# A scan's input product on GpSimd, and a small mean product one slot later

## The diff under test

The product du of delta and u for the next batch leaves VectorE's `pre_delta` in slot 13 and becomes `pre_du` on GpSimd, in the same slot, behind that slot's state product and ahead of its scatter. It waits for delta, and for the last reader of its buffer. The product for the first batch runs on GpSimd ahead of the loop. The two small products m of the second norm of the batch before (`post_shift`), which stood on GpSimd behind the state product of slot 8, ahead of two scatters, now stand behind that of slot 9.

```diff
+            def pre_du(b, p):
+                pool.wait_ge(S["delta_ready"], b + 1)
+                if not early(b, 2):
+                    pool.wait_ge(S["dbu_ready"], (b - 1) * NS)
+                nc.gpsimd.tensor_tensor(du[:, p].rearrange("p h l -> p (h l)"), delta[:, p],
+                                        xs[:, p].rearrange("p h l -> p (h l)"), ALU.mult
+                                        ).then_inc(S["du_ready"], 1)
...
-                    if n == 8 and not early(b, 1):
+                    if n == 9 and not early(b, 1):
                         post_shift(b - 1)
                     if n == 11 and not late(b, 2):
                         pre_shift(b + 2, p)
+                    if n == 13 and not late(b, 1):
+                        pre_du(b + 1, 1 - p)
...
             pre_shift(1, 1)
+            pre_du(0, 0)
             pool.wait_ge(S["turned"], CHUNKS)
...
                 nc.vector.scalar_tensor_tensor(delta[:, p], zt[:], 0.0, az[:], ALU.max, ALU.add
                                                ).then_inc(S["delta_ready"], 1)
-                dve.wait_ge(S["delta_ready"], b + 1)
-                nc.vector.tensor_tensor(du[:, p].rearrange("p h l -> p (h l)"), delta[:, p],
-                                        xs[:, p].rearrange("p h l -> p (h l)"), ALU.mult
-                                        ).then_inc(S["du_ready"], 1)
```

## The program it belongs to

```python
xs = silu(causal_conv(layer_norm(x) @ in_proj_w))          # u
delta = softplus(dr @ dt_proj_w + dt_proj_b)
deltaA  = exp(einsum('bld,dn->bldn', delta, A))
deltaBu = einsum('bld,bln,bld->bldn', delta, B, u)
h = dA * h + dBu                                           # step by step over l, for 16 states n
y = einsum('bdn,bn->bd', h, Ct) + u * D
x = x + layernorm((y * silu(res)) @ out_proj_w + residual)
x = x + layernorm(experts(layernorm(x)))                   # top 4 of 16, routed
```

## Where the time went without the edit

| | before |
|---|---|
| time, median of 3 runs | 1741.92 us (1737.24 to 1745.84) |
| profiled execution | 1744.99 us |
| its span | 1742.9 us |
| TensorE busy | 1442.0 us (83%) |
| VectorE busy | 1466.3 us (84%) |
| GpSimd busy | 1222.2 us (70%) |
| ScalarE busy | 1063.4 us (61%) |
| states times C on GpSimd, 256 products | 604.7 us, 2364 ns each |
| scan on VectorE, 256 | 585.0 us, 2285 ns each |
| input product pD on VectorE, 256 | 313.8 us, 1226 ns each |

### One profiled run, no edit

The page is one execution under the profiler, slowest core; times in us unless marked ns, Lnnn a source line. Parts: engine busy times, 40 slices in busy tenths (PEclk is TensorE's granted clock), DMA queues, the critical chain, the costliest instruction groups (busy, mean ns, idle before and its releaser), DMA issues. The chain is left out here.

```text
span 1742.9 us, 27420 instructions
## 1 busy us (share of the span) xinstructions
PE 1442.0 (83%) x7081; PEld 833.8 (48%) x7081; DVE 1466.3 (84%) x2122; ACT 1063.4 (61%) x2135; POOL 1222.2 (70%) x1044
## 2 busy tenths in 40 slices
PE   3688889888888898898888878772499999999966
PEld 1333334333333343343333333331399989999822
DVE  3799999999998999999999999895377777777747
ACT  2765765765766657668667576454366666766601
POOL 3165588888887888788888877887476767677700
PEclk9699999999998999999999999996699999999989
DMA  6122222232332222322322223124244444434387
GB/s 73 56 74 72 74 87 104 90 109 78 106 110 80 87 104 90 109 100 88 112 81 102 84 82 108 69 80 130 84 118 119 115 114 119 122 112 119 98 289 265
DMA packets 139304, 183.52 MB, mean 105 GB/s; under 512 B 47683, under 2 KB 113999, under 8 KB 130966
## 3 DMA queue, kind: packets, MB, share of 16 engines
q1 hardware_dynamic: 108054, 133.75, 24.7%
q0 software_dynamic: 21504, 42.26, 7.1%
q10 hardware_dynamic: 9600, 5.79, 1.1%
HBM read 127.21 MB, written 56.60 MB: 105 GB/s over the span
## 5 line engine op out<-in xcount | busy, mean ns | idle before, releaser
L759 POOL TENSOR_TENSOR hc<-hs_wd,cs_bd 128x1024 f32<-128x1024 f32 x256 | 604.7, 2364 | 92.6 <-DVE hs_wd L930 75.5
L930 DVE TENSOR_TENSOR_SCAN hs_wd<-dA,pD 128x1024 f32<-128x1024 f32 x256 | 585.0, 2285 | 7.8
L1247 PE MATMUL pY<-hc,ident 128*128 128x512 f32 x1024 | 505.3, 612 | 3.9 <-POOL hc L759 3.1
L1491 POOL DMA_INDIRECT expert_out<-yo,xr x288 | 288.2, 1001 | 128.1 <-issue 97.7
L919 DVE TENSOR_TENSOR pD<-du,pB 128x1024 f32<-128x1024 f32 x256 | 313.8, 1226 | 31.8 <-PE pB L1238 10.7
L809 POOL DMA_INDIRECT expert_rows<-rows,slu x224 | 236.7, 1057 | 79.7 <-issue 35.5
L1247 PEld LDWEIGHTS pY<-hc,ident 128*128 128x128 f32 x1024 | 198.0, 197 | 194.1 <-issue 180.9
L569 ACT ACTIVATE dA<-delta,a_neg 128x512 f32<-128x512 f32 x256 | 182.8, 714 | 135.5 <-DVE hs_wd L930 86.9
L1552 DVE TENSOR_SCALAR ut<-pU,bu 128x256 f32<-128x256 f32 x288 | 126.4, 479 | 111.0 <-PE pU L1620 110.5
L1238 PE MATMUL pB<-bcs,sel 96*128 96x512 bf16 x256 | 102.5, 401 | 95.5 <-DVE pD L919 95.1
L572 ACT ACTIVATE dA<-delta,a_neg 128x511 f32<-128x511 f32 x256 | 180.9, 707 | 0.0
(11 more groups left out here) (215 smaller groups left out, 2007.9 us busy)
## 6 DMA issues: line engine op xcount, KB each, us to landing
cs_bd<-c_rows SPq DMA_DIRECT2D x64, 1024.0 KB, 4.6
xr<-expert_rows SPq DMA_DIRECT2D x144, 194.0 KB
yk<-expert_out SPq DMA_DIRECT2D x16, 1024.0 KB, 8.7
expert_out<-yo,xr POOLq DMA_INDIRECT x288
xa<-in_L_attn_x_dram SPq DMA_DIRECT2D x16, 256.0 KB, 2.8
xb<-in_L_attn_x_dram SPq DMA_DIRECT2D x16, 256.0 KB, 3.3
x_mid<-x1s SPq DMA_DIRECT2D x16, 256.0 KB, 2.4
xm<-x_mid SPq DMA_DIRECT2D x16, 256.0 KB, 6.2
```

The lines of the kernel that those rows point to most:

```text
L759: nc.gpsimd.tensor_tensor(hc[:, n % RING].rearrange("p (h l) -> p h l", h=HALF), hs[:, n % RING].rearrange("p (h l) -> p h l", h=HALF), cs ...
L930: nc.vector.tensor_tensor_scan(hs[:, n % RING], dA[:, n % RING], pD[:], 0.0, ALU.mult, ALU.add).then_inc(S["h_done"], 1)
L1247: last = mm(pY[:, h * L:(h + 1) * L], ident[:], hc[:, n % RING, h * L:(h + 1) * L], start=(n == 0), stop=(n == NS - 1))
L1491: nc.gpsimd.indirect_dma_start(yk_d, bass.IndirectOffsetOnAxis(ap=ids[:, u, sx, ID:ID + 1], axis=0), yo[:, u % 4, sx, :], None, bounds_che ...
```

## Measured

The edit hardly moved the run time (-0.36%).

Over 20 runs of each kernel the median was 1739.0 us before and 1733.86 us after, ratio 0.9964 with a 95% interval of 0.9946 to 0.9982: faster by 0.36%, 5 to 6 us. The forecast was 1725.5 us; 18.3 us were to come out of VectorE's path, and about a third of that arrived.

A forecast was written before the change was run, and what follows sets the result against it. VectorE was taken to bound the scan stage, at 68.10 - 1.22 = 66.88 us a batch; 15 x 1.22 = 18.3 us saved, less about 2 us for late du or logits and the first product, gave 1725.5 us (1718 to 1738).

The forecast's parts named there:

- VectorE set the pace: Scan stage: VectorE bounds each batch, 68.10 us between x1s, falling to 66.88 us without the 1.22 us product du.
- GpSimd kept up: Scan stage: with du (2.37 us) added and the 1.60 us wait removed, GpSimd needs 66.35 us, just below VectorE's 66.88.
- du came in time: Slot 13: du on GpSimd would be ready near 760.5, when the drive that reads it would start; tight in this batch.
- all of it lies on the path: VectorE, between slot 13 and the next batch's first drive: all 1.22 us of du counts, 15 x 1.22 = 18.3 us.
- should give back the 1.60 us: GpSimd before m: placing m later removes its 1.60 us wait for ScalarE's reciprocal deviation in each batch.
- What was feared of the later m: Slot 13: later m delays VectorE's logits some 1.5 us a batch; with GpSimd at 67.95 us, about 1760 us; slower: 0.09.

## Looking back

### Why the gain came to a third of the forecast

**The main cause.** The change made the operation before the moved one slower. Delta, the factor from which the moved product du is made, stays on VectorE and reads two tensors in SBUF. In 12 of 14 batches it ran beside GpSimd's state product (states times C) of slot 13 and was held: it ended about 1.1 us behind that product and took 3.1 to 3.65 us for 1.22 us of work. This hold is called the blocking below. With GpSimd's order in slot 13 turned round, so that it makes du first and its state product behind it, delta took 1.22 us in every batch and the kernel 1718.5 us, against 1733.9 us for the change as made. This is shown by the run: same work, another order, 15 us.

**Right: VectorE set the pace, GpSimd kept up, and du came in time.** The forecast had VectorE need 66.88 us for a batch. In a batch without the blocking, and without a fall of TensorE's clock (below), it took 66.3 to 66.7 us. GpSimd was not the limit: the order that makes it wait longer was the faster one. In the loop VectorE never waited for du, which was ready 2.4 to 4.5 us ahead of the product that reads it.

**Wrong: "all of it lies on the path", 18.3 us.** The product taken out was priced by its row (1.22 us), and its neighbour was taken to stay as it was. The mis-sized term is delta: 1.22 us in the sum, 3.31 us by its median after. Of some 17 us taken out in 14 batches, 11.6 us went there, since the kernel before paid 13.8 us for such meetings and the kernel after 25.4 us. That the kernel before already paid could be read from its trace: some delta and du had taken 3.3 to 4.1 us, and in the tile's view the longest stood beside the median. The one batch that the forecast was read from, of 68.10 us, had no such meeting; the mean of 14 batches was 69.7 us.

**Wrong: the later m "should give back the 1.60 us", as pure gain.** The forecast counted GpSimd's wait before the small mean products m, 1.60 us in the batch it read (the shortest of the 14 full batches; 3.2 to 3.9 us in the others), as time to be won. Taking it away won VectorE nothing. The wait had made GpSimd late, so that in about half of the batches scatters, and not a state product, stood beside delta and du. With m alone moved the kernel took 1764.3 us, 23 us more than the kernel before in the same set of runs (1741.5 us), and delta was long in nearly every batch; with du alone moved it took 1721.1 us. What was feared of the later m, that it would hold up the logits that VectorE wants by 1.5 us a batch, did not happen: VectorE's wait for them went from 14.9 to 15.4 us in all.

**What stood behind it.** Delta had been held for 25.4 us in all, and 1733.9 less that is about 1708 us; with delta free the kernel took 1718.5 us. In 13 of its 14 batches TensorE's granted clock fell to 0.50 (1.2 GHz instead of 2.4) for 3.4 us, beginning 1.1 to 2.3 us behind 1.77 us of idle time in which TensorE had waited for ScalarE, and VectorE then waited 1.15 us or so for the rows of B that TensorE spreads. With that idle time filled by two matmuls whose result nobody reads the clock stayed up and the kernel took 1701.7 us. So the worth of moving du was hidden by two events: the blocking, which decided the measured outcome, and the clock. Batches without blocking and without a wait of 1 us or more for the rows of B took 67.5 to 68.2 us with du on VectorE (the kernel before with its state product held back) and 66.3 to 66.7 us with du on GpSimd, which agrees with the 1.22 us forecast; the kernel before with the idle time filled as well was not run.

The blocking is what the Trainium skill says on its page "SBUF — State Buffer", sections "Who interferes with whom" and "Summary: rules for kernel authors": a VectorE instruction with two SBUF inputs contends with a GpSimd instruction that reads SBUF, and the second to be issued waits until the first has finished. The traces here agree with one exception. Of the 15 deltas made inside the loop of the kernel after, 13 began while a state product was under way and ended 1.08 to 1.10 us after its end, and one that began 0.80 us ahead of the product took 1.22 us. The exception began 0.20 us ahead of the product, while a scatter of GpSimd was still under way, and was held all the same (3.65 us). The clock agrees with the Trainium skill's page "TensorE: Matmul & The Clock Gate", Part 1, by which the throttled state is the default and activity releases it: here it fell behind idle time and stayed up when that was filled.

### What to carry to other kernels

Before work is moved between VectorE and GpSimd, look at the shortest, median and longest time of each operation beside it, not at the mean: two lengths for one shape mean that it meets something, and a change of order decides how often. A wait on an engine that is not the bottleneck may be what keeps it out of another's way. When the first limit is removed, look at once for what then waits, TensorE's granted clock behind short idle times among it.

### What the runs showed of the hardware that was not expected

- Which operations of VectorE are held: delta and du (both inputs in SBUF) were, by 1.9 to 2.4 us in the 12 long deltas of the kernel after, beside a state product of 2.35 us. The product pD (one input in PSUM) overlapped a state product about 190 times in the trace of the kernel before, 98 times by 1 us or more, and never took more than 1.23 us; the scan, whose second input lies in PSUM, never took more than 2.29 us.
- The hold goes both ways. The 13 scatters of GpSimd that began well inside a delta or du of the kernel before took 1.80 to 1.94 us instead of 0.96 to 1.06, and ended about 0.9 us behind it. Where delta began first and went through in 1.22 us, the state product that followed took 2.54 to 2.64 us instead of 2.36 (four times in the kernels before and after).
- To begin first was not always enough for delta. In those four batches the scatter ahead of the state product had begun 0.09 to 0.19 us before delta. Where it had begun 0.39 us or more before, delta was held until the state product had ended, though it had begun up to 0.60 us ahead of that product (4.05 us, the longest in the kernel before). Why is not shown.
- An added wait gained time: the kernel before with GpSimd's state product held back took 1728.4 us, 0.9914 (0.9884 to 0.9945) of its time without.
- Two matmuls without use, in idle time of 1.77 us once in a batch, took the kernel from 1718.5 to 1701.7 us, since TensorE's granted clock did not fall to 0.50 behind it.
